# A two-layer vision transformer tower: two orders changed on GpSimd and ScalarE, score maxima split in the row layout

**Trace summary.** One profiled execution on the slowest core, in us unless ns is written; L12 is line 12 of the kernel. 1 busy time (PEld: TensorE's weight loads), 2 busy tenths in 40 slices (PEclk: granted clock), 3 DMA queues, 4 the chain that ended last, 5 costly groups with the idle time before them and its releaser, 6 DMA issues.

```text
span 4726.6 us, 118758 instructions
## 1 busy us (share of the span) xinstructions
PE 4265.1 (90%) x37256; PEld 2929.7 (62%) x37256; DVE 2971.1 (63%) x8668; ACT 2648.0 (56%) x6209; POOL 2161.1 (46%) x2759
## 2 busy tenths in 40 slices
PE   6999999999999999999999999999999999999986
PEld 4666666666666666666666666666666666666653
DVE  4666666666666666666666666666666666666662
ACT  1455655655555555555556556556555555555553
POOL 3444444444444444444444444444444444444432
PEclk8899999999999999999999999999999999999997
DMA  3344444444444445435444444444444444454331
GB/s 94 76 72 73 75 72 73 71 73 76 70 70 78 72 66 80 74 62 81 74 66 77 71 73 73 73 74 70 72 78 70 68 79 73 64 81 75 62 50 24
DMA packets 389120, 337.47 MB, mean 71 GB/s; under 512 B 56016, under 2 KB 380752, under 8 KB 380752
## 3 DMA queue, kind: packets, MB, share of 16 engines
q1 hardware_dynamic: 389072, 336.85, 43.3%
HBM read 81.23 MB, written 19.37 MB: 21 GB/s over the span
## 4 chain that ended last, share of the span: by engine, by line
PE 66%; issue 10%; POOL 10%; ACT 8%; DVE 6%; DVEq 0%; POOLq 0%; SPq 0%; ACTq 0%; DMA 0%
PE sc_bank L912 11%; PE mx_bank L890 11%; PE work L976 10%; PE work L987 9%; PE av_bank L933 8%; PE work L933 4%; PE work L963 4%; PE work L944 3%; POOL rstd L397 3%; ACT xn L550 2%; DVE maxes L646 2%; PE work L998 2%; PE work L1119 2%; POOL tok L432 2%; POOL res L424 2%
## 5 line engine op out<-in xcount | busy, mean ns | idle before, releaser
L646 DVE TENSOR_REDUCE maxes<-mx_bank 128x2 f32<-128x394 f32 (+1 forms) x3072 | 1645.3, 560 | 950.5 <-PE mx_bank L890 929.7
L507 ACT ACTIVATE probs<-sc_bank 128x394 f32<-128x394 f32 (+1 forms) x3072 | 1435.5, 498 | 484.2 <-PE sc_bank L912 476.6
L890 PE MATMUL mx_bank<-stack_k,stack_q 96*128 96x197 bf16 (+1 forms) x6144 | 1021.7, 253 | 187.1 <-DVE maxes L646 176.7
L912 PE MATMUL sc_bank<-stack_q,stack_k 99*128 99x197 bf16 (+1 forms) x6144 | 1036.0, 252 | 67.9 <-ACT probs L507 59.1
L890 PEld LDWEIGHTS mx_bank<-stack_k,stack_q 96*128 96x128 bf16 (+1 forms) x6144 | 547.1, 107 | 574.9 <-DVE maxes L646 281.4
L380 POOL TENSOR_TENSOR parts<-rest,ones 128x394 bf16<-128x394 f32 x384 | 324.0, 844 | 1266.4 <-DVE rest L689 1266.4
L912 PEld LDWEIGHTS sc_bank<-stack_q,stack_k 99*128 99x128 bf16 (+1 forms) x6144 | 532.6, 106 | 317.8 <-ACT probs L507 253.0
L1018 PE MATMUL work<-const,xin 128*128 128x192 f32 (+1 forms) x3072 | 544.9, 327 | 0.9 <-DVE down_b L636 0.8
L933 PE MATMUL av_bank<-probs,val 128*32 128x197 f32 x8192 | 528.6, 341 | 0.0
L1018 PEld LDWEIGHTS work<-const,xin 128*128 128x128 f32 (+1 forms) x3072 | 456.9, 166 | 28.4 <-DVE down_b L636 1.3
L523 ACT ACTIVATE parts<-work,const 128x394 bf16<-128x394 f32 x384 | 226.0, 589 | 430.6 <-PE work L976 426.1
(11 more groups left out here) (121 smaller groups left out, 6532.7 us busy)
## 6 DMA issues: line engine op xcount, KB each, us to landing
xin<-x_dram SPq DMA_DIRECT2D x64, 1182.0 KB, 5.2
stack_q<-parts SPq DMA_DIRECT2D x768, 98.5 KB, 3.6
stack_k<-parts SPq DMA_DIRECT2D x768, 98.5 KB, 5.0
stack_q<-parts SPq DMA_DIRECT2D x768, 49.2 KB, 4.4
stack_k<-parts SPq DMA_DIRECT2D x768, 49.2 KB, 2.4
out_dram<-res SPq DMA_DIRECT2D x64, 192.0 KB
out_dram<-res SPq DMA_DIRECT2D x64, 103.5 KB
stack_q<-mparts SPq DMA_DIRECT2D x384, 9.2 KB
```

The lines of the kernel that those rows point to most:

```text
L507: nc.scalar.activation(probs[0:ROWS[T], q % 2, T, 2 * hp:2 * hp + 2, :], sc_bank[step % 2][0:ROWS[T], 0:2 * S].rearrange("p (h s) -> p h s ...
L646: nc.vector.tensor_reduce(maxes[0:ROWS[T], 2 * b + T, h:h + 2], mx_bank[step % 2][0:ROWS[T], 0:2 * S].rearrange("p (h s) -> p h s", h=2), ...
L890: last = nc.tensor.matmul(mx_bank[step % 2][0:ROWS[T], h * S:(h + 1) * S], part(stack_q[s], KS, h0 + h, b, COLS[T]), part(stack_k[s], KS, ...
L912: last = nc.tensor.matmul(sc_bank[step % 2][0:ROWS[T], h * S:(h + 1) * S], part(stack_k[s], KM, h0 + h, b, COLS[T]), part(stack_q[s], KM, ...
```

**Timings so far.**

| | before |
|---|---|
| time, median of 3 runs | 4728.9 us (4727.74 to 4728.94) |
| profiled execution, time / span | 4728.42 us / 4726.6 us |
| TensorE matmul (PE) busy | 4265.1 us, 90% |
| TensorE weight load (PEld) busy | 2929.7 us, 62% |
| VectorE (DVE) busy | 2971.1 us, 63% |
| ScalarE (ACT) busy | 2648.0 us, 56% |
| GpSimd (POOL) busy | 2161.1 us, 46% |
| mean granted TensorE clock | 0.965 |
| chain that ended last | PE 66%, issue 10%, POOL 10%, ACT 8%, DVE 6% |

**Task.**

```python
tokens = concat(cls, patches @ W_map.T + b_map) + pos            # 197 x 192 an image
x = layernorm(tokens, over both axes) * ln_w + ln_b
h = tokens + attention_1(x)        # 12 heads of 16, softmax(q k / sqrt(16)) v
h = h + attention_2(layernorm(h)) @ w_proj + b_proj
f = (relu(layernorm(h) @ W1.T + b1) @ W2.T + b2) @ Wo.T + bo
out = h + layernorm(f) * gamma + beta
```

**Modification.** On GpSimd, the copy of the token rows with the value bias (tok) and the scales and shifts of the second layer's normalisation are moved ahead of the sums that make the FFN's output rows (res); tok comes first of the three. On ScalarE, the evacuation of the second image's values of layer 2 is moved behind the normalisation that feeds the up projection. The score maxima were transposed to 12 partitions by f32 matmuls against the identity, negated on ScalarE, split there on 12 partitions by VectorE, and sent by three DMAs a layer. Now VectorE splits them into bf16 parts in the row layout (128 partitions, 48 columns), bf16 matmuls against the negated identity transpose the 36 columns of parts, ScalarE copies them once, and one DMA a layer sends them.

```diff
--- before.py
+++ after.py
@@ -217,9 +217,10 @@
         stack_q = [sb(f"stack_q{s}", [P, HEADS, W], BF16) for s in (1, 2)]
         stack_k = [sb(f"stack_k{s}", [P, HEADS, W], BF16) for s in (1, 2)]
         maxes = sb("maxes", [P, NT, HEADS])
-        mparts = [sb(f"mparts{s}", [HEADS, PARTS, W], BF16) for s in (1, 2)]
-        mneg = [sb(f"mneg{s}", [HEADS, W]) for s in (1, 2)]
-        mrest = [sb(f"mrest{s}", [HEADS, W]) for s in (1, 2)]
+        max_parts = sb("max_parts", [P, NT, PARTS, HEADS], BF16)
+        max_rest = sb("max_rest", [P, NT, HEADS])
+        minus_ident = sb("minus_ident", [P, P], BF16)
+        mparts = [sb(f"mparts{s}", [PARTS * HEADS, W], BF16) for s in (1, 2)]
         val = [sb(f"val{s}", [P, NT, HEADS, 2 * DH]) for s in (1, 2)]
         probs = sb("probs", [P, 2, 2, 4, S])
         attT = sb("attT", [P, FOURS, IMGS, S])
...
@@ -324,11 +325,10 @@
                         sp.dma_start(stack[DH * j:DH * (j + 1), h0:h1_, :],
                                      parts[s][p0:p1, g, part, :]).then_inc(stack_in[piece][s], 16)
 
-            def load_max(s, u):
-                sp.wait_ge(msplit_done[s], u + 1)
-                for part in range(PARTS):
-                    sp.dma_start(stack_q[s][KS + part:KS + part + 1, :, :], mparts[s][:, part, :]
-                                 ).then_inc(mrows_in[s], 16)
+            def load_max(B, s):
+                k, n = B.job(f"mt{s + 1}")
+                sp.wait_ge(read[k], n)
+                sp.dma_start(stack_q[s][KS:KM, :, :], mparts[s][:, :]).then_inc(mrows_in[s], 16)
 
             def store(u):
                 sp.wait_ge(res_done, IMGS * (u + 1))
...
@@ -417,20 +417,21 @@
                         nc.gpsimd.tensor_tensor(image(yg, b), image(yn, b),
                                                 c("gam").unsqueeze(1).broadcast_to((P, 2, D)),
                                                 ALU.mult).then_inc(yg_done, 1)
+                if B.a:
+                    if B.c1:
+                        pool.wait_ge(h1_done, IMGS * (i + 1))
+
+                    nc.gpsimd.tensor_tensor(tok[:], tok_next[:], c("bv1").unsqueeze(1).broadcast_to((P, NT, D)),
+                                            ALU.add).then_inc(tok_kept, 1)
+                if B.c1:
+                    scales_and_shifts(0, i, mv_done[0], eps_added[0], rstd_done[0], shift_done[0])
+                if B.c3:
                     if above(32 * u):
                         pool.wait_ge(stored, 32 * u)
                     for b in range(IMGS):
                         pool.wait_ge(yg_done, IMGS * u + b + 1)
                         nc.gpsimd.tensor_tensor(image(res, b), image(yg, b), image(h2b, b),
                                                 ALU.add).then_inc(res_done, 1)
-                if B.c1:
-                    scales_and_shifts(0, i, mv_done[0], eps_added[0], rstd_done[0], shift_done[0])
-                if B.a:
-                    if B.c1:
-                        pool.wait_ge(h1_done, IMGS * (i + 1))
-
-                    nc.gpsimd.tensor_tensor(tok[:], tok_next[:], c("bv1").unsqueeze(1).broadcast_to((P, NT, D)),
-                                            ALU.add).then_inc(tok_kept, 1)
                 if B.c1:
                     split(B, 1, i, (0, 1, 2))
                 if B.e:
@@ -523,17 +524,16 @@
                     nc.scalar.activation(parts[s][:, g, 0, :], work[k][:, 0:W], ACT.Identity,
                                          bias=group_b[s][:, g:g + 1]).then_inc(high_done[s], 1)
 
-            def high_max(B, s, u):
+            def max_rows(B, s, u):
 
                 if above(u):
-                    act.wait_ge(mrows_in[s], 16 * PARTS * u)
+                    act.wait_ge(mrows_in[s], 16 * u)
                 k, n = B.job(f"mt{s + 1}")
                 act.wait_ge(full[k], n)
-                nc.scalar.mul(mparts[s][:, 0, :], work[k][0:HEADS, 0:W], -1.0)
-                nc.scalar.mul(mneg[s][:], work[k][0:HEADS, 0:W], -1.0).then_inc(read[k], 1)
-
-            def values(B, s):
-                for b in range(IMGS):
+                nc.scalar.copy(mparts[s][:, :], work[k][0:PARTS * HEADS, 0:W]).then_inc(read[k], 1)
+
+            def values(B, s, images=range(IMGS)):
+                for b in images:
                     k, n = B.job(f"v{s + 1}_{b}")
                     act.wait_ge(full[k], n)
                     for T in range(2):
@@ -579,7 +579,7 @@
                         act.wait_ge(yg_done, IMGS * (i - 2))
                     row_norm(2, y, yn, shifty_done, i - 2, yn_done)
                 if B.c2:
-                    high_max(B, 1, i - 1)
+                    max_rows(B, 1, i - 1)
                 if B.c1:
                     row_norm(0, h1_next, xn1, shift_done[0], i, xn_done[0])
                     evacuate(B, "xt2", xT[1])
@@ -589,7 +589,7 @@
                 elif B.c1:
                     beside_2(2)
                 if B.a:
-                    high_max(B, 0, i + 1)
+                    max_rows(B, 0, i + 1)
                     values(B, 0)
                 if B.e:
                     evacuate(B, "xt1", xT[0])
@@ -598,9 +598,12 @@
                 if B.e:
                     high_parts(B, 0, i + 2, (0, 1, 2))
                 if B.c1:
-                    values(B, 1)
+                    values(B, 1, (0,))
                 if B.c2:
                     row_norm(1, h2, xn2, shift_done[1], i - 1, xn_done[1])
+                if B.c1:
+                    values(B, 1, (1,))
+                if B.c2:
                     evacuate(B, "ft", fT)
                 if B.c2:
                     k, n = B.job("up")
...
@@ -631,6 +634,7 @@
                 last = nc.vector.memset(t[DB:DB + 1, :, :], 1.0)
             last.then_inc(zeroed, 1)
             dve.wait_ge(const_in, 16)
+            nc.vector.tensor_scalar(minus_ident[:], ident, -1.0, None, ALU.mult)
             dve.wait_ge(fold_full, 2)
             nc.vector.tensor_copy(down_w[:], work[0][:, 0:D])
             nc.vector.tensor_copy(down_b[:], work[1][:, 0:D]).then_inc(fold_read, 1)
@@ -667,18 +671,18 @@
                         rden[0:R, T::2, heads].unsqueeze(3).broadcast_to((R, IMGS, 4, DH)), ALU.mult)
                 last.then_inc(read[k], 1)
 
-            def max_rest(B, s, u):
-                k, n = B.job(f"mt{s + 1}")
-                dve.wait_ge(read[k], n)
-                nc.vector.tensor_tensor(mrest[s][:], mneg[s][:], mparts[s][:, 0, :],
-                                        ALU.subtract).then_inc(mrest_done[s], 1)
-
-            def max_split(B, s, u):
-                dve.wait_ge(mrest_done[s], u + 1)
-                nc.vector.tensor_copy(mparts[s][:, 1, :], mrest[s][:]).then_inc(mmid_done[s], 1)
-                dve.wait_ge(mmid_done[s], u + 1)
-                nc.vector.tensor_tensor(mparts[s][:, 2, :], mrest[s][:], mparts[s][:, 1, :],
-                                        ALU.subtract).then_inc(msplit_done[s], 1)
+            def split_maxima(passes):
+
+                dve.wait_ge(mx_read, STEPS * (passes + 1))
+                nc.vector.tensor_copy(max_parts[:, :, 0, :], maxes[:]).then_inc(mhigh_done, 1)
+                dve.wait_ge(mhigh_done, passes + 1)
+                nc.vector.tensor_tensor(max_rest[:], maxes[:], max_parts[:, :, 0, :],
+                                        ALU.subtract).then_inc(mrest_done, 1)
+                dve.wait_ge(mrest_done, passes + 1)
+                nc.vector.tensor_copy(max_parts[:, :, 1, :], max_rest[:]).then_inc(mmid_done, 1)
+                dve.wait_ge(mmid_done, passes + 1)
+                nc.vector.tensor_tensor(max_parts[:, :, 2, :], max_rest[:], max_parts[:, :, 1, :],
+                                        ALU.subtract).then_inc(msplit_done, 1)
 
             def rests(B, s, u, groups):
                 if 0 in groups and above(3 * u):
@@ -767,6 +771,8 @@
                         output_rows(B, step)
                     if B.c1 and step == 19:
                         normalise(B, 0, i, 0)
+                if B.c2:
+                    split_maxima(B.passes)
                 if B.c1:
                     if above(i):
                         dve.wait_ge(h1_kept, i)
@@ -781,9 +787,6 @@
                         dve.wait_ge(h1_done, IMGS * i + b + 1)
                         row_statistics(h1_next, i, bst_done[0], tiles()[2 * b:2 * b + 2])
                     row_aggregates(0, i, bst_done[0], mv_done[0])
-                if B.c2:
-                    max_rest(B, 1, i - 1)
-                    max_split(B, 1, i - 1)
                 if B.c1:
                     dve.wait_ge(shift_done[0], i + 1)
                 if B.e:
@@ -813,12 +816,11 @@
                         embedded_images(B, step)
                     if B.c2 and step == 19:
                         normalise(B, 1, i - 1, 0)
+                if B.a:
+                    split_maxima(B.passes + int(B.c2))
                 if B.c2:
                     normalise(B, 1, i - 1, 1)
                     normalise(B, 1, i - 1, 2)
```

(20 more changed lines are left out.)

**Effect.** The edit saved 6.2% of the run time.

| | before | after |
|---|---|---|
| time, median | 4728.9 us | 4433.4 us (4431.9 to 4435.5) |
| ratio to before, 95% interval | | 0.9376 (0.936 to 0.9392) |
| span of the profiled execution | 4726.6 us | 4433.7 us |
| mean granted TensorE clock | 0.965 | 0.985 |

The change saves 295.5 us. That is 4.77 us in each of the 62 iterations that embed a unit beside attention 1; 60 of them have all five parts. The time lies in the predicted range, near its lower end.

A forecast was written before the change was run, and what follows sets the result against it. TensorE was taken as the bound, so its waits count: 1.8 + 0.8 + 1.25 = 3.85 us per iteration, by 62 is 239 us, giving 4490 us, range 4425 to 4585 (faster 0.92).

The forecast's parts named there:

- The token rows: Embedding, layer 1 to 2: with tok first on GpSimd, VectorE's embedding rows start earlier and TensorE's 2.01 us wait shrinks; 1.8 us per iteration.
- The clock: TensorE behind the embedding wait: about 3.2 us at clock 0.50 may return to full; up to 1.6 us, half counted, 0.8.
- The normalisation: ScalarE, second layer: normalisation freed from standing behind the second image's values; transposes and up projection about 1.25 us earlier.
- The split of the maxima: Score maxima, both layers: removed operations all off the path, four new ones ahead of a normalisation waiting for TensorE; 0 us.
- The way to the slower side: TensorE waits about 1 us per layer for four chained split operations, tok's wait moves to the scales; near 4790 us, slower 0.05.
- its sum with all of the clock: Whole kernel: forecast if the low-clock stretch behind the embedding wait is recovered in full rather than half; 4440 us.

**Why the prediction was right, and where its sum was off.**

The measured cause: in each of 62 iterations TensorE lost two waits, one behind GpSimd's token rows (in the embedding) and one behind ScalarE's copy of values (ahead of the up projection), and with both of them a stretch at half its clock. With both new orders and the old split of the maxima the kernel took 4459.9 us instead of 4728.9 us; the new split made it 4433.4 us.

1. The token rows, 1.8 us forecast. The step said that VectorE's embedding rows wait for the token rows, which GpSimd does after two FFN sums and the scales. It held. With GpSimd's order changed, the stretch that holds the wait took 8.74 us instead of 10.35 us, 1.61 us less, and 2.04 us less with the new split beside it. The forecast 1.8 us lies between them.

2. The clock, 0.8 us forecast, half of what might be had. Here the sum was too small. The low stretch lasted 3.41 us by the trace, not about 3.2 us. The four projection matmuls that ran behind the wait at a granted clock of 0.50 run at 1.00 after the change, and their stretch takes 4.72 us instead of 6.10 us: 1.38 us an iteration, 86 us. That this is the clock's own share is shown by extra matmuls put into the two waits with no order changed: the clock behind the first stayed at 1.00, and the stretch took 4.73 us. What the prediction got wrong is that the clock's share belongs to one place. The term came true because the same change took away the second wait too. With GpSimd's order alone the half clock moved to the up projection, some 36 us further on, and gave the gain back: 100 us were saved, 1.6 us an iteration, the bare wait. With ScalarE's order alone 131 us were saved, of which 1.3 us an iteration are that order's own, and 0.8 us came from the clock at the other place, where it fell in 20 of 54 iterations instead of all, though the wait there had not changed. The two savings add up to 230 us; both orders together saved 269.5 us, and the clock stayed at 1.00.

The Trainium skill, "TensorE: Matmul & The Clock Gate", section "What's actually happening", says that the gate is set by how busy the array has been of late. The trace agrees as far as the two orders go together: TensorE idled 5.8 us an iteration before and 3.2 us with both orders, and the clock fell in 54 and in none of 54 iterations. The other kernels leave it open: with extra matmuls in both waits TensorE idled 3.3 us, and the clock still fell in 43 of 54 iterations, with the same idle time in these as in the 11 others.

The Trainium skill, "TensorE: Matmul & The Clock Gate", section "HAM oscillation", counts half of the time at the low clock as lost. By the mean clock, (1 - 0.965) x 2 x 4727 = 331 us lay at half the clock before and (1 - 0.985) x 2 x 4434 = 133 us after; half of the difference is 99 us, an estimate by that section of the Trainium skill. The stretches measured 86 us behind the embedding and at most 6 us in the up projection.

3. The normalisation, 1.25 us forecast. The step said that ScalarE's copy of the second image's values held up a normalisation whose inputs were there, and it held. The stretch from the first value matmul to the first transpose went from 4.21 to 2.98 us, 1.23 us, the same in each kernel with this order. The term was right; the up projection behind it is 0.1 us shorter too, 1.33 us in all.

4. The split of the maxima, 0 forecast. This step failed: it put all that the old split did, the three VectorE operations on 12 partitions among them, off the path. They were on the path through GpSimd. With both orders and the old split, GpSimd's first small operation for the second layer's scales took 0.53 us beside the first of VectorE's three (mrest, 1.05 us), and 0.20 us where that was gone, in every one of 54 iterations; the next but one took 1.13 us instead of 1.01 us. So the last of them, for which VectorE's embedding rows wait, came 0.44 us later after the token rows, and TensorE waited 0.40 us for the maxima behind those rows. By the times that is 4459.9 - 4433.4 = 26.5 us, 0.43 us an iteration. The Trainium skill, "GPSIMD Engine Reference", section "Specifications", says that GpSimd shares its SBUF interfaces with VectorE and contends with VectorE instructions that have two SBUF inputs; mrest has two, and the 0.53 us against 0.20 us agree. Put into the kernel alone, the split gained nothing (ratio 0.9999), which fits a term of 0 by its number and not by its reason: it took 0.46 us from the embedding, and the mean clock fell from 0.965 to 0.958.

5. The way to the slower side, that TensorE waits for the four chained operations of the new split, did not come. They took 0.93 us together (2441.83 to 2442.76 us) while TensorE had the attention's matmuls with the values to run, and it waited for them only three times in the whole execution after the change, 5.5 us in all, in the first and last iterations (at 80, 136 and 4379 us). The sum of that step was off as well: 4790 us is one wait of 1 us an iteration, and one in each of the two layers would be about 4853 us.

The four measured terms, 1.61 + 1.38 + 1.33 + 0.43 = 4.75 us, by 62 are 294.5 us, where 295.5 us were measured. The prediction had 3.85 us; it was short by 0.58 us of clock, 0.43 us of the split and 0.08 us of the normalisation, and 0.19 us long on the token rows. So the time came out below even its sum with all of the clock, 4440 us. The 62 are a round count: 60 iterations have every part, and by the traces they lose 283 of the 292.9 us by which the two profiled spans differ. What stays open is what, besides the idle time, decides when the clock falls: why the half clock outlasted the extra matmuls at the second wait, and why with ScalarE's order alone it came in some iterations and not in others.

**What to carry to other kernels.**

When an in-order engine serves several units of a pipeline, put first the operation that a bottleneck engine hangs on, however short, and the sums that only the output needs last; look for such places by what ended the bottleneck's idle time. Price a half clock over the whole iteration: removing one of two waits may only move the low stretch to the other, so the gains of single edits need not add up. An operation of another engine that seems to have slack can still stretch the small operations that run beside it.

**What was not expected of the hardware.**

The low stretch of the granted clock has no fixed place. Before, it came behind the embedding in 54 of 54 iterations. With GpSimd's order alone, which cuts the wait in the embedding, it came in 43 of 54 at the second wait, ahead of the up projection; with ScalarE's order alone, which cuts the second wait, in 20 of 54 at the first; with the new split alone, in 30 at the first and 24 at the second; with both orders, in none. In the kernel with ScalarE's order alone the same 2.0 us wait was followed by the half clock in 20 iterations and not in 34. With extra matmuls in both waits it came in 43 of 54 at the second place, though in the iteration shown TensorE was busy for 3.17 of the 4 us ahead of it and for all of the 4 us before those.
